# Two of three wide additions on GpSimd become accumulating transfers from SBUF to SBUF

## What was changed

Of a pair's three wide additions on GpSimd, the first two become transfers that GpSimd issues (`dma_start` with `accum_op`), from quads 1 and 2 of `scaled` onto quad 0 of the same buffer. Each is 128 partitions by 1,024 f32, 512 KB. The second waits until the first has landed, and the third wide addition, which stays on GpSimd, until the second has. The steps that `part_added` counts for a pair go from five to three.

```diff
-POOL_STEPS = 5
+POOL_STEPS = 3
...
+        moved_in = sem("moved_in")
...
+            def move_in(p, n):
+
+                halves = scaled[:, p % 2]
+                pool.wait_ge(act_scaled, HALF * p + 2 * n + 2)
+                if n > 1:
+                    pool.wait_ge(moved_in, DMA * ((QUAD - 2) * p + n - 1))
+                nc.gpsimd.dma_start(halves[:, 0].rearrange("p b n -> p (b n)"),
+                                    halves[:, n].rearrange("p b n -> p (b n)"),
+                                    accum_op=ALU.add).then_inc(moved_in, DMA)
+
             def add_pair(p):
                 halves = scaled[:, p % 2]
                 total = halves[:, 0]
-                for n in range(1, QUAD):
-                    pool.wait_ge(act_scaled, HALF * p + 2 * n + 2)
-                    if n > 1:
-                        pool.wait_ge(part_added, POOL_STEPS * p + n - 1)
-                    nc.gpsimd.tensor_tensor(total, total, halves[:, n], ALU.add).then_inc(part_added, 1)
+                pool.wait_ge(moved_in, (QUAD - 2) * DMA * (p + 1))
+                pool.wait_ge(act_scaled, HALF * (p + 1))
+                nc.gpsimd.tensor_tensor(total, total, halves[:, QUAD - 1], ALU.add).then_inc(part_added, 1)
                 four = total.rearrange("p b (h n) -> p b h n", n=MAPS)
-                pool.wait_ge(part_added, POOL_STEPS * p + 3)
+                pool.wait_ge(part_added, POOL_STEPS * p + 1)
                 nc.gpsimd.tensor_tensor(total[:, :, 0:2 * MAPS], total[:, :, 0:2 * MAPS],
                                         total[:, :, 2 * MAPS:4 * MAPS], ALU.add).then_inc(part_added, 1)
-                pool.wait_ge(part_added, POOL_STEPS * p + 4)
+                pool.wait_ge(part_added, POOL_STEPS * p + 2)
...
                 done += GATHERS
+                move_in(p, 1)
+                move_in(p, 2)
                 add_pair(p)
```

## What the kernel has to compute

```python
e = jnp.stack([tbl_0[ids[:, 0]], ..., tbl_31[ids[:, 31]]], axis=1)   # 512 x 32 x 32
x0 = prev = e
for W in (filter_0, filter_1):                  # (1, 32*32, 128), (1, 32*128, 128)
    z = jnp.einsum('bhd,bmd->bhmd', x0, prev)
    b, h, m, d = z.shape
    cur = jax.nn.relu(jnp.einsum('bpd,pn->bnd', z.reshape(b, h * m, d), W[0]))
    prev = cur
    outs.append(cur)
z = jnp.sum(jnp.concatenate(outs, axis=1), axis=-1)
h = jnp.concatenate([z, dense_ctx], axis=1)
h = jnp.maximum(h @ W_top1 + b_top1, 0.0)
h = jnp.maximum(h @ W_top2 + b_top2, 0.0)
y = h @ W_top3
```

## Baseline

| what | before |
|---|---|
| time, median of 3 (lowest to highest) | 917.85 us (915.33 to 918.99) |
| the profiled execution's own time | 918.58 us |
| its span | 916.8 us |
| busy: TensorE matmul / VectorE / ScalarE / GpSimd | 858.0 / 744.5 / 653.1 / 726.8 us |
| mean granted TensorE clock | 0.994 of full speed |
| moved by DMA | 60.24 MB, mean 66 GB/s |
| first wide addition of the first pair starts at | 68.03 us |

### Profiler output for the unedited kernel

How to read it: one execution, slowest core, us unless ns; L and a number is a source line. 1 busy time by engine, 2 the same in 40 slices (tenths; PEclk the granted TensorE clock), 3 DMA queues, 4 the chain that set the end, 5 groups by cost and what they waited for, 6 DMA issues and landing times.

```text
span 916.8 us, 13307 instructions
## 1 busy us (share of the span) xinstructions
PE 858.0 (94%) x3452; PEld 647.4 (71%) x3452; DVE 744.5 (81%) x2287; ACT 653.1 (71%) x2198; POOL 726.8 (79%) x452
## 2 busy tenths in 40 slices
PE   0079999999999999999999999999999999999988
PEld 0036777777777777777777777777777777777853
DVE  4035998888889888888889888888888988888892
ACT  2048777777878777777788777777788777777822
POOL 7778998888898888888898888777777777777840
PEclk9999999999999999999999999999999999999999
DMA  7064333333211333333221233333222123200000
GB/s 198 13 170 99 73 72 72 73 94 95 62 47 43 68 73 73 73 94 96 61 55 46 58 73 73 70 93 92 70 46 46 47 69 70 70 1 1 1 1 0
DMA packets 32113, 60.24 MB, mean 66 GB/s; under 512 B 10148, under 2 KB 17540, under 8 KB 28069
## 3 DMA queue, kind: packets, MB, share of 16 engines
q1 hardware_dynamic: 27941, 57.29, 25.9%
q0 software_dynamic: 4096, 2.11, 1.5%
HBM read 55.17 MB, written 4.20 MB: 65 GB/s over the span
## 4 chain that ended last, share of the span: by engine, by line
PE 91%; POOL 3%; issue 2%; DMA 1%; DVE 1%; ACT 1%; SPq 1%
PE vec_sums L616 13%; PE vec_sums L617 13%; PE vec_sums L618 13%; PE act_sums L618 13%; PE act_sums L616 13%; PE act_sums L617 13%; PE ps L606 12%; POOL emb L223 3%; PE ps L610 1%; PE vec_sums L710 1%; DVE cur L517 1%; DMA x_shift<-x_rows 0%; PE act_sums L705 0%; PE ps L598 0%; ACT scaled L376 0%
## 5 line engine op out<-in xcount | busy, mean ns | idle before, releaser
L376 ACT ACTIVATE scaled<-act_sums,xs 128x128 f32<-128x128 f32 x2048 | 585.5, 369 | 177.1 <-PE act_sums L618 176.1
L517 DVE SCALAR_TENSOR_TENSOR cur<-vec_sums,xs,cur 128x128 f32<-128x128 f32 x1920 | 522.5, 340 | 37.8 <-PE vec_sums L618 36.8
L235 POOL TENSOR_TENSOR scaled<-scaled 128x1024 f32<-128x1024 f32 x192 | 461.4, 2403 | 110.2 <-ACT scaled L376 106.8
L616 PE MATMUL vec_sums<-w_lo,cur_hi 128*128 128x512 f32 x512 | 250.9, 490 | 0.4 <-DVE cur L517 0.4
L616 PE MATMUL act_sums<-w_lo,cur_hi 128*128 128x512 f32 x512 | 201.9, 394 | 2.7 <-DVE cur_lo L485 1.5
L617 PE MATMUL vec_sums<-w_hi,cur_hi 128*128 128x512 f32 x512 | 200.7, 392 | 0.0
L618 PE MATMUL vec_sums<-w_hi,cur_lo 128*128 128x512 f32 x512 | 200.6, 392 | 0.0
L618 PE MATMUL act_sums<-w_hi,cur_lo 128*128 128x512 f32 x512 | 200.1, 391 | 0.0
L617 PE MATMUL act_sums<-w_hi,cur_hi 128*128 128x512 f32 x512 | 199.7, 390 | 0.0
L223 POOL DMA_INDIRECT emb<-tbl,ids_sb x128 | 124.3, 971 | 35.1 <-issue 27.9
L606 PE MATMUL ps<-z,w 128*128 128x512 f32 x256 | 131.5, 597 | 1.9 <-DVE z L449 1.9
(11 more groups left out here) (71 smaller groups left out, 278.3 us busy)
## 6 DMA issues: line engine op xcount, KB each, us to landing
x_shift<-x_rows SPq DMA_DIRECT2D x124, 256.0 KB, 4.4
x_four<-x_rows SPq DMA_DIRECT2D x124, 64.0 KB, 3.6
x_shift<-x_rows SPq DMA_DIRECT2D x124, 64.0 KB, 4.5
x_rows<-xt SPq DMA_DIRECT2D x16, 256.0 KB
emb<-tbl,ids_sb POOLq DMA_INDIRECT x128, 2.4
scaled<-w SPq DMA_DIRECT2D x4, 512.0 KB, 6.3
wt<-W_top SPq DMA_DIRECT2D x2, 512.0 KB, 6.1
picks_sb<-picks SPq DMA_DIRECT2D x1, 384.0 KB, 3.8
```

What stands on the lines that cost most here:

```text
L235: nc.gpsimd.tensor_tensor(total, total, halves[:, n], ALU.add).then_inc(part_added, 1)
L376: last = nc.scalar.activation(scaled[:, p % 2, q, e % 2, i * MAPS:(i + 1) * MAPS], act_sums[:, j % ACT_BANKS, i * MAPS:(i + 1) * MAPS], AC ...
L517: nc.vector.scalar_tensor_tensor(out=cur1[:, c % 2, e, :], in0=vec_sums[:, unit % VEC_BANKS, i * MAPS:(i + 1) * MAPS], scalar=xs[:, c % CU ...
L616: nc.tensor.matmul(bank, hi, w1_lo[:, maps], start=True, stop=False)
```

## Forecast, written ahead of the run

GpSimd's chain was to replace TensorE as the bound: 40 pairs of 20.75 us (830), 24 of 18.35 (440), about 66 us ahead and 34.5 behind sum to 1,370; predicted 1,380 us, range 1,180 to 1,680.

## On the chip

New time over old: 1.272, so slower.

The kernel with the change takes 1,167.53 us, median of 4 runs (1,165.53 to 1,174.25), against 918.42 us for the kernel before beside it: 1.272 times as long (95% interval 1.268 to 1.276), slower by 249 us.

The account below looks back on a forecast made before the run.

Parts of the forecast that it names:

- TensorE has the bound, GpSimd little slack: TensorE's matmuls are 91% of the chain of waits; GpSimd has some 2 to 3 us of slack a pair.
- The chain of a pair: On GpSimd: gathers 2.4 us, two transfers of d each, then 4.75 us from the last wide addition to the next gather.
- The size of d: Each 512 KB accumulating transfer on GpSimd, with about 1 us of issue, was estimated at 6.8 us.
- Accumulation costs a second read: An accumulating transfer also reads its destination; no separate size was given.
- The break: A pair stays under TensorE's 12.6 us only if d is at most 2.7 us, or 3.9 us in pairs without gathers.
- The clock would not matter: The clock can fall in the gaps, but TensorE's 12.6 us a pair leave room for that.

## Afterwards

### Why the prediction was right in direction and too high in size

**The main cause.** GpSimd runs in order, and the change put two dependent transfers into its order, each about 5.3 us from issue to what follows, where two additions of 2.4 us had been. A pair grew from 12.8 to 17.6 us on average in the first 40 pairs, in which GpSimd issues gathers too, and from 12.7 to 15.2 in the last 24; 40 times 4.8 and 24 times 2.5 are 252 us, and the kernel became 249 us slower. TensorE, the bound before, was left waiting. The chain of waits from the last instruction backwards shows it: 52% DMA and 5% TensorE, after 91% TensorE before. Four runs confirm it. With transfers of the same size and number issued beside the work, from a weight tile onto a spare tile, and waited for only one pair later, the kernel took 0.998 of the time before; one of GpSimd's wide additions was left out there to make room for the issues. The gathers moved behind the first transfer, nothing else changed, gave back 84 us. With the transfers cut to an eighth of their bytes the kernel took 942.2 us. With one of the two transfers alone it took 1,009 us, where a sum by pairs had said 1,000.

**TensorE has the bound, GpSimd little slack: held.** The prediction said that time freed on GpSimd is worth nothing and that a longer chain there costs in full. GpSimd's busy time fell by 201 us, and the kernel became 249 us slower. Busy time does not hold the waits for landings: 448.6 us on GpSimd. One reading was off: the slack of "2 to 3 us" a pair. In the pair of the kernel before that it read, GpSimd waits 0.83 us for ScalarE (0.21, 0.31 and 0.31), and over all 64 pairs 1.7 us on average (106.8 us). The sum did not use this figure.

**The chain of a pair: held.** The prediction summed gathers 2.4, two transfers of d (the time from a transfer's issue to what follows it on GpSimd) and 4.75 us to the next gather. One pair of the trace after has 2.35, 5.23, 5.12 and 4.71, together 17.41 us.

**The size of d: the step that failed.** The prediction took d as 6.8 us and bounded it by 5.3 and 9.2. It came out at 5.34 us on average, with a median of 5.2. With the pairs' measured times the sum closes: from 65.6 us, where the first pair's gathers start, to 774.2, where the 40th `part` ends, are 709 us (830 predicted); from there to the last `part` 365 (440 predicted); then 28 us to the end (34.5 predicted). That is 1,167 us. Of the 203 us between 1,370, the predicted sum, and this, 196 lie in the pairs, and nearly all of those are d (128 times 1.46 is 187). Two errors went into it. The landing was put at 5.8 us and took 4.7 by the median. And 1 us was added for the issue, which an "issue to landing" time already holds (0.9 of the 4.7); what does come on top, from the landing to GpSimd's next instruction, is 0.56 us before the second transfer and 0.07 us before the addition. The 5.8 us had no working; the nearest row of the same size was 512 KB loads of 6.3 us, which were made in the first microseconds among many other loads. A plain copy of 512 KB within SBUF lands in 2.9 us. The range began at d of 5.3 us, though the page before also showed 256 KB loads that landed after 4.4 us; with that as the lower bound the range would have begun near 1,063 us (1,370 less 128 times 2.4).

The Trainium skill (DMA: Bandwidth & Descriptors, "Anatomy of one DMA — SWDGE (gpsimd) path") fits a transfer that GpSimd issues by 2.0 us and its bytes at 436 GB/s, by which 512 KB would take an estimated 3.2 us. The copy of 2.9 us agrees roughly. The accumulating transfer of 4.7 us does not follow that fit, and the measurement decides: from 64 KB (2.4 us) to 512 KB (4.7 us) the further 448 KB took 2.3 us, an estimated 199 GB/s.

**Accumulation costs a second read: the extra cost is there, its mechanism is not shown.** An accumulating transfer took 1.8 us longer than a copy of the same bytes. Whether that is the read of the destination, the adding or the descriptors no run separates.

**The break: held.** The prediction said that a pair stays under TensorE's 12.6 us while d is at most 2.7 us, or 3.9 us without gathers. With each transfer cut to 64 KB the median landing was 2.4 us, but d averaged 3.3 us in the first 40 pairs and 3.5 in the others, pulled up by landings of up to 7.7 us. The pairs with gathers averaged 13.4 us (12.8 before), above the break, and the others 12.5 (12.7 before), below it.

**The clock would not matter: held.** The first row below, from the trace of the kernel after, is a matmul before which TensorE had stood for 4.96 us, waiting for VectorE. From 409 to 413 us the granted clock is 0.50 of full speed, the 1.2 GHz level, and from 415 us on 1.00, the 2.4 GHz level; a matmul takes 0.63 us at the lower one and 0.39 at the higher. Over the stretch of the last row the clock is 0.52, and 0.91 from 100 to 400 us (columns: stretch, us, busy us by engine, clock, DMA share, GB/s):

```profile
409.37 0.80 PE L627 MATMUL vec_sums<-w_lo,cur_hi 128*128 128x512 f32 x1 [4.96 <-DVE cur L528]
...
100.00:400.00 300.00, 245.02 (x906) 181.00 (x906) 186.96 (x599) 170.57 (x581) 141.16 (x119) 0.91 0.56 112
409.00:415.00 6.00, 5.63 (x14) 4.43 (x15) 6.00 (x20) 1.25 (x5) 1.81 (x2) 0.52 0.50 94
```

The matmuls' busy time grew by 82 us over the run, but TensorE stands in only 5% of the chain, and still waits 169.6 us for VectorE. The lower clock came behind the waiting in the stretch shown. That it costs little rests on these shares: no run held the clock fixed.

**Contention, which the prediction did not price, cost an estimated 30 us.** Landings take from 4.5 to 8.2 us, and the timelines of GpSimd and SyncE show when they are late. SyncE issues the loads of x for every second pair. Of the 39 steps from one pair's end to the next among the first 40 pairs, the 20 in which a transfer was under way beside these loads (or within 3 us after their last issue) averaged 18.0 us and the other 19 averaged 17.1; in the last 24 it was 15.4 us in 17 and 14.7 in 7. The differences add up to 29 of the 249 us. The traces show that the two coincide; no run took the loads away. Where no instruction stood waiting for the landings, with the same traffic beside the work, landings of 6.6 us left the kernel's time alone.

### What to carry to other kernels

A transfer that the next instruction of the same engine waits for costs that engine its whole way from issue to landing, so compare that time with the instruction it replaces: 5.2 us against 2.4 here, however idle the engine looks afterwards. If such a transfer is used at all, put independent work between its issue and its wait (1,084 us in place of 1,168 here, with the gathers put there), or let two be in flight (1,016 us), both still slower than 918. When you draw a landing time from another row, take one in the same conditions, and don't add the issue again.

### What was not expected of the hardware

An accumulating transfer of 512 KB within SBUF landed in 4.7 us where a copy took 2.9. It was cheaper than the loads of 512 KB at the start of the kernel (6.3 us). And 67 MB of such transfers beside the kernel before, with one of GpSimd's wide additions left out, left its time unchanged (0.998), with the DMA engines' share of the software queue going from 1.5% to 41.2%. The Trainium skill (SBUF — State Buffer, its opening lines and "Terms") states that engines and DMA reach SBUF by separate ports and can't contend; by that rule the matmuls would keep their time, and their busy total in that run was 856.8 us, 858.0 before.
